# Four moves in the attention loop of a one-core decoder layer: query scalings one step later, key scalings ahead of a norm, bias additions in other steps, one gate product earlier

## Chip, cores, metric

One core of one Trainium2 chip runs the whole kernel. The time is that of the device, in microseconds (us), from the start of the program to its end; with one core it is that core's time. Three executions of the kernel before gave 779.83, 781.29 and 783.87 us, so its median is 781.29 us.

## What is computed

The reference is one decoder layer in float32 over eight sequences of 112 tokens of width 512. Three blocks follow each other, each with a layer norm ahead of it and a residual behind it. In the first block every pair of positions is masked at this length, so its softmax is uniform and its output is a mean over the sequence; the kernel does that in its head, which the change does not touch. The second block is a cross attention of 16 heads (width 32) against two key sets of one context, 257 image positions and 118 text positions; the third is a mixture of 8 experts.

```python
# block 2, per batch element b (x: 112 x 512, context: 375 x 512)
q     = rms_norm(xn @ q_w.T + q_b) * norm_q_w
k_img = rms_norm(img @ k_img_w.T + k_img_b) * norm_k_img_w      # and k for the text part
probs = softmax(q k.T / sqrt(32))                               # one softmax per key set
x     = x + (txt_x + img_x) @ o_w.T + o_b                       # o_b is the bias spoken of here
# block 3
gate, up = xn @ Wg[e], xn @ Wu[e];  h = silu(gate) * up;  out = sum_e weight[e] * (h @ Wd[e])
```

## The kernel before

Every float32 product of the projections and experts is split into high and low halves of the operands and done as three matmuls in a row (lines 305 to 307). The program has four parts in time: a head (to about 100 us), 32 attention steps (about 100 to 335 us), the first expert (to about 400 us), and seven experts whose gate and up products run by a seven-product block scheme (to the end).

An attention step n is batch element b = n // 4 and group g = n % 4 of four heads. It is written out by hand for each engine; the engines meet at semaphores. What stands in the code for one step:

- TensorE (the loop at line 727): `pv(n-1)` (line 630, its matmuls at line 642) multiplies the turned probabilities of the step before by the values; `turn(n, 0)` and `turn(n, 1)` (line 614, matmuls at line 626) transpose the probabilities of step n; `scores(n+2)` (line 600, matmuls at line 610) makes the scores of the step after next; then come one or two pieces of other work from the list STEPS (line 74) with `turn(n, 2)` between them. That other work is the keys and values of the next batch element in steps 0 to 23, and in steps 24 to 31 (the code calls them m = 0 to 7) the output projection `("o", b)` and the transposition `("t2", b)` of the normed output (line 655, matmuls at line 659). At step 30 a gate product of the first expert stands ahead of that. These pieces share two PSUM banks in turn: piece u waits until piece u-2 has been read.
- ScalarE (line 1039): the copies of the first two transposed tiles (`turned`, line 984), the softmax exponentials with row sums (`exps`, line 970), and evacuations; in steps 25 to 31 also the two activations that make a reciprocal root (`x2_root`, line 999) and the norm itself (`x2_norm`, line 1003).
- VectorE (line 1461): reciprocals of the row sums (line 1398), the addition of the projected output to X (`x2_add`, line 1420), the addition of the value bias (`diagonal`, line 1410), the row maxima (`maxima`, line 1393), the copy of the third transposed tile (`turned`, line 1404), then in steps 25 to 31 the sums of the output's norm (`x2_sums`, lines 1230 to 1425) and its finish (`x2_rstd`, line 1427, which waits for ScalarE's root), then key and query scalings (`key_norm`, lines 1283 and 1285; `q_norm`, line 1300; `q_refine` and `key_refine`, three operations at lines 1222 to 1226) and the low halves of the context (`ctx_rest`, line 1240).
- GpSimd (line 1810): squares of the keys, the scaling of the probabilities by the reciprocals (`normalise`, line 1791, operations at line 1796), squares of queries and text keys, and `add_bias` (line 1768, operation at line 1770), which adds the output bias to X for one batch element.

Who waits for whom: `scores(n)` waits for the scaled keys (`k_fin`), at b = 0 and b = 4 for the scaled queries (`q_fin`), and for all exponentials of step n-1. `turn(n, 0)` waits for `normalise(n)`. `pv(n)` waits for all three copied tiles of step n. The second half of the queries belongs to batch elements 4 to 7, so its scaled group g is first read by `scores(16 + g)`, which TensorE meets in step 14 + g. The four scalings of a batch element's keys are read by its four `scores`; for element 7 that is in steps 26 to 29.

```python
                if m >= 1:
                    x2_sums(m - 1)
                    x2_rstd(m - 1)
```

Of the kernel before, what the change touches and what calls it, by code (L numbers as in the profile page):

```python
# [15 lines left out]
C = D // P  # L16
# [3 lines left out]
N = B * G  # L20
# [49 lines left out]
UNITS += [("v0", 1), ("s", 1), ("qs", 0)] + [("q", 1, c) for c in range(C)] + [("v1", 1), ("v2", 1)]  # L70

QSTEP = 9

STEPS = [((u, b), (v, b)) for b in range(2, B - 1) for u, v in (("k0", "k1"), ("v0", "k2"), ("v1", "k3"), ("v2", "s"))]
STEPS += [((u, B - 1), (v, B - 1)) for u, v in (("k0", "k1"), ("k2", "k3"), ("v0", "s"), ("v1", "v2"))]
# [20 lines left out]
def decoder(nc, x, ctxT, ctx_txt, ctx_last, wkv, wo_attn, bo4, wkT, wkiT, wvT, wviT, wqT, woT, ob, cols,  # L96
            wg, wu, wd, wr, out):
    with ExitStack() as ctx:
# [334 lines left out]
        def _(pe):  # L433
# [238 lines left out]
            def dense(unit):  # L672

                if unit is None:
                    return
                kind, b = unit
                if kind[0] == "k":
                    keys(b, int(kind[1]))
                elif kind[0] == "v":
                    values(b, int(kind[1]))  # L680
                elif kind == "s":
                    square_sums(b)
                elif kind == "o":
                    project_out(b)
                elif kind == "t2":
                    turn_x2(b)
                else:
                    logits(b)

            def first_product(e, part, c, up):  # L690

                n, t0 = 8 * e + 4 * part + c, part * HALF
                if not up:
                    if n == 0:
                        pe.wait_ge(exp_done, 8 * N)
                        for b in range(4):
                            until_read(pe, ("t2", b))
                    if c == 0 and part == 0:
                        pe.wait_ge(e_lo_done[0], C * (e + 1))
                    if n == 4:  # L700

                        pe.wait_ge(hf_done, 1)
                    elif n > 2:
                        pe.wait_ge(hf_done, n - 1)
                elif c == 0 and part == 0:
                    pe.wait_ge(e_lo_done[1], C * (e + 1))
                wh, wl, done = (eu_hi[0], eu_lo[0], up_mm) if up else (eg_hi[0], eg_lo[0], gate_mm)
                o = unit_banks(e, part, c)[int(up)]
                for k in range(C):
                    mm = mm3(pe, ps[:, o, 0:HALF], wh[:, k, c * P:(c + 1) * P], wl[:, k, c * P:(c + 1) * P],  # L710
                             xt_hi[:, k, t0:t0 + HALF], xt_lo[:, k, t0:t0 + HALF], k == 0, k == C - 1)
                mm.then_inc(done, 1)
# [14 lines left out]
            for n in range(N):  # L727
                if n:
                    pv(n - 1)
                turn(n, 0)  # L730
                turn(n, 1)
                if n + 2 < N:
                    scores(n + 2)
                if n == QSTEP:
                    query_sums(1)
                if n == N - 2:

                    first_product(0, 0, 0, False)
                dense(STEPS[n][0])
                turn(n, 2)  # L740
                dense(STEPS[n][1])


            def down(e, part):
# [49 lines left out]
                mm.then_inc(block_mm[u], 1)  # L794


            first_product(0, 0, 1, False)
            pv(N - 1)
            first_product(0, 0, 0, True)
            turn_x2(6)  # L800
# [413 lines left out]
        def _(dve):  # L1214
# [65 lines left out]
            def key_norm(b, c):  # L1280
                o = KR[b % 3][:, c, :]
                w = col[:, NKI + c:NKI + c + 1]
                dve.scalar_tensor_tensor(o[:, 0:IMGP], o[:, 0:IMGP], w, ka[:, 0:IMGP], ALU.mult, ALU.mult).then_inc(k_fin, 1)
                w = col[:, NK + c:NK + c + 1]
                dve.scalar_tensor_tensor(o[:, IMGP:KEYS], KX[:, c, b, :], w, ka[:, IMGP:KEYS], ALU.mult, ALU.mult)\
                   .then_inc(k_fin, 1)
# [11 lines left out]
            def q_norm(h, c):  # L1298
                qf = in4(QF[:, c, h * HALF:(h + 1) * HALF])
                dve.scalar_tensor_tensor(qf, qf, qscale[:, c:c + 1], qa[h], ALU.mult, ALU.mult).then_inc(q_fin, 1)  # L1300
# [126 lines left out]
            def x2_rstd(b):  # L1427
                s = slice(b, b + 1)
                dve.wait_ge(ln2_root, b + 1)
                refine(rstd[:, s], lnr0[:, s], lna[:, s], lnx[:, s]).then_inc(dve_own, 1)  # L1430
                dve.wait_ge(dve_own, own.next())
                dve.scalar_tensor_tensor(nmr[:, s], mv[:, b, 0:1], -1.0, rstd[:, s], ALU.mult, ALU.mult).then_inc(ln2_done, 1)
# [28 lines left out]
            def attend(n):  # L1461
                b, g = divmod(n, G)
                m = n - 4 * (B - 2)
                if n + 1 < N:
                    reciprocals(n + 1)
                if m >= 1:
                    x2_add(m - 1)
                if n:
                    unit = STEPS[n - 1][1]
                    if unit and unit[0] == "s":  # L1470
                        key_mean(unit[1])
                    diagonal(n - 1)
                if n + 2 < N:
                    maxima(n + 2)
                if n == QSTEP:
                    q_mean(1)
                if m >= 6:
                    t_parts(m - 2)
                elif m >= 2:
                    xt_rest(m - 2)  # L1480
                turned(n)
                if m >= 1:
                    x2_sums(m - 1)
                    x2_rstd(m - 1)
                if n < 2:
                    key_norm(1, n + 2)
                if n == QSTEP + 2:
                    q_refine(1)
                if n - QSTEP - 2 in range(C):
                    q_norm(1, n - QSTEP - 2)  # L1490
                if b and b < B - 1:
                    if g == 0:
                        key_refine(b + 1)
                    elif g == 1:
                        key_norm(b + 1, 0)
                        key_norm(b + 1, 1)
                    elif g > 1:
                        key_norm(b + 1, g)
                if g == 2 and b + 3 < B:
                    ctx_rest(b + 3)  # L1500
                if n == N - 9:
                    for c in range(C):
                        wo_rest(c)
                elif n == N - 6:
                    dve.wait_ge(wr_hi_done, 1)
                    lo(wr_lo[:, :, 0:E], wr_raw[:, :, :], wr_hi[:, :, 0:E]).then_inc(wr_lo_done, 1)
# [190 lines left out]
        def _(pool):  # L1697
# [70 lines left out]
            def add_bias(b):  # L1768
                pool.wait_ge(xn1_done, b + 1)
                pool.tensor_tensor(X[:, b, :], X[:, b, :], ob_sb[:], ALU.add).then_inc(ob_done, 1)  # L1770
# [39 lines left out]
            def attend(n):  # L1810
                b, g = divmod(n, G)
                m = n - 4 * (B - 2)
                if b < B - 3:
                    if g == 1:
                        key_squares(b + 2, 0)
                        key_squares(b + 2, 1)
                    elif g > 1:
                        key_squares(b + 2, g)
                elif b == B - 3 and g in (1, 2):
                    key_squares(b + 2, 2 * g - 2)  # L1820
                    key_squares(b + 2, 2 * g - 1)
                if m == 0:
                    o_rest(0)
                if n + 1 < N:
                    normalise(n + 1)
                if m >= 0 and m < 6:
                    o_rest(m + 1)
                if n in (0, 3, 4, 7):
                    query_squares(1, (0, 3, 4, 7).index(n))
                if g == 0 and b + 2 in range(TB, B):  # L1830
                    if b + 2 == TB:
                        for c in range(C):
                            until_read(pool, ("kt", 1, c))
                    text_squares(KXS[:, b + 2, :], lambda c: KX[:, c, b + 2, :], ksq[:, 0:TXT])
                if m == 3 or m == 4:
                    e_rest(0, 0, m - 3, m - 2)
                elif m == 5:
                    for c in range(2, C):
                        e_rest(0, 0, c, c + 1)
                elif m >= 6:  # L1840
                    for c in range(2 * (m - 6), 2 * (m - 6) + 2):
                        e_rest(0, 1, c, c + 1)
                if n % 3 == 2 and n < N - 8:
                    if n == 2:
                        pool.wait_ge(d_ob, 16)
                    add_bias(n // 3)
                if m == 0:
                    pool.wait_ge(fill_mm, AT["v2", B - 1] + 1)
                    pool.memset(f(wr_hi[:]), 0.0).then_inc(wr_zero, 1)
                    pool.memset(f(wr_lo[:]), 0.0).then_inc(wr_zero, 1)  # L1850
# [107 lines left out]
```

## Time and profile before

| what | value |
|---|---|
| median of 3 executions | 781.29 us (779.83 to 783.87) |
| the profiled execution | 778.82 us |
| its span, first to last instruction | 776.8 us |
| mean granted TensorE clock over the span | 0.997 of full |
| busy share TensorE, VectorE, ScalarE, GpSimd | 96%, 63%, 49%, 64% |

The profiled execution is 2.47 us below the median of the three others, and its time is 2.0 us above its span. All rows below are of this one execution. A busy TensorE says that a matmul was under way, so the share does not show how fast the matmuls went; the granted clock does.

### The profile page before, as it was taken

How to read it: one execution, taken by the hardware profiler on the slowest of the kernel's cores; microseconds unless marked ns; L12 is line 12 of the kernel's file. 1: busy time of each engine (PE TensorE's matmuls, PEld its weight loads, DVE VectorE, ACT ScalarE, POOL GpSimd, SP SyncE). 2: the span in 40 equal slices, each digit the busy share in tenths (PEclk: the TensorE clock that was granted, in tenths of full speed). 3: DMA queues.
4: the chain of work that ended last, by engine and by line, in shares of the span. 5: the costliest groups of instructions: out<-in, count | busy, mean ns of one | idle time of the engine just before them, and what ended most of it. 6: DMA issues, size and time to landing. Idle time of an engine off the chain costs nothing.

```text
span 776.8 us, 12344 instructions
## 1 busy us (share of the span) xinstructions
PE 745.3 (96%) x4631; PEld 627.3 (81%) x4631; DVE 491.8 (63%) x724; ACT 382.1 (49%) x960; POOL 497.1 (64%) x408
## 2 busy tenths in 40 slices
PE   5999999999999889899999999999999999999998
PEld 4779777777777666688889889898898898898986
DVE  3678565777766688648845736647449357366463
ACT  4533668777778688736323333423334143334220
POOL 2764267786886857708398865956947758659500
PEclk9999999999999999999999999999999999999999
DMA  9721011011010111052011112131021111111102
GB/s 286 274 95 42 1 41 42 2 42 42 2 42 2 55 56 56 1 163 96 1 54 55 55 55 67 42 109 55 6 104 55 55 54 55 55 56 53 55 1 95
DMA packets 21532, 48.09 MB, mean 62 GB/s; under 512 B 2033, under 2 KB 3569, under 8 KB 20961
## 3 DMA queue, kind: packets, MB, share of 16 engines
q1 hardware_dynamic: 21472, 47.31, 18.3%
q8 instruction: 37, 0.61, 0.3%
q14 instruction: 23, 0.18, 0.1%
HBM read 43.61 MB, written 1.84 MB: 59 GB/s over the span
## 4 chain that ended last, share of the span: by engine, by line
PE 75%; DVE 11%; ACT 6%; issue 3%; DMA 2%; POOL 1%; SPq 0%; DVEq 0%; ACTq 0%; POOLq 0%
PE ps L305 23%; PE ps L307 22%; PE ps L306 22%; ACT prob L977 5%; PE ps L610 2%; PE ps L626 2%; DVE tmp L1573 2%; DMA X<-in_x 2%; DVE blk L1578 2%; DVE nmax L1393 1%; PE ps L642 1%; DVE h_lo L1218 1%; DVE u L1573 1%; POOL prob L1796 1%; DVE stats L1230 1%
## 5 line engine op out<-in xcount | busy, mean ns | idle before, releaser
L1796 POOL TENSOR_TENSOR prob<-prob,prec 112x1028 f32<-112x1028 f32 x64 | 94.2, 1494 | 38.9 <-DVE prec L1398 38.1
L977 ACT ACTIVATE prob<-ps,nmax 112x257 f32<-112x257 f32 (+1 forms) x256 | 102.9, 428 | 32.8 <-DVE nmax L1393 32.8
L1895 POOL TENSOR_TENSOR w_res<-w_raw,w_hi 128x512 fp32r<-128x512 f32 x56 | 90.8, 1633 | 31.8 <-ACT w_hi L838 31.2
L305 PE MATMUL ps<-ed_hi,h_hi 128*128 128x512 f32 x224 | 88.0, 393 | 1.1 <-DVE h_lo L1218 0.6
L1589 DVE SCALAR_TENSOR_TENSOR acc<-ps,wtok,acc 128x512 f32<-128x512 f32 x56 | 41.7, 748 | 72.7 <-PE ps L307 72.7
L306 PE MATMUL ps<-ed_lo,h_hi 128*128 128x512 f32 x224 | 87.3, 390 | 0.0
L307 PE MATMUL ps<-ed_hi,h_lo 128*128 128x512 f32 x224 | 87.2, 389 | 0.0
L306 PE MATMUL ps<-t_lo,w_hi 128*128 128x448 f32 x224 | 82.0, 366 | 0.0
L305 PE MATMUL ps<-t_hi,w_hi 128*128 128x448 f32 x224 | 81.9, 366 | 0.0
L1807 POOL TENSOR_TENSOR ed_lo<-ed_raw,ed_hi 128x512 fp32r<-128x512 f32 x32 | 40.9, 1311 | 54.3 <-ACT ed_hi L838 54.3
L1168 ACT ACTIVATE blk<-blk 128x896 f32<-128x896 f32 x28 | 26.7, 954 | 90.7 <-DVE blk L1573 90.7
L838 ACT ACTIVATE h_hi<-blk 128x896 fp32r<-128x896 f32 x28 | 26.8, 957 | 89.8 <-DVE blk L1578 89.8
L1393 DVE TENSOR_REDUCE nmax<-ps 112x4 f32<-112x1028 f32 x64 | 57.0, 933 | 14.0 <-PE ps L610 13.9
L1895 POOL TENSOR_TENSOR s_lo<-s_raw,w_hi 128x512 fp32r<-128x512 f32 x42 | 65.5, 1559 | 0.0
L306 PE MATMUL ps<-xt_lo,w_hi 128*128 128x448 f32 x168 | 61.5, 366 | 0.0
L305 PE MATMUL ps<-xt_hi,w_hi 128*128 128x448 f32 x168 | 61.5, 366 | 0.0
L838 ACT ACTIVATE w_hi<-s_raw 128x512 fp32r<-128x512 f32 x42 | 26.0, 620 | 60.5 <-POOL s_raw L1891 60.5
L977 ACT ACTIVATION_READ_ACCUMULATOR prob<-ps,nmax 112x1 f32 x256 | 55.7, 218 | 0.0
L305 PEld LDWEIGHTS ps<-ed_hi,h_hi 128*128 128x128 f32 x224 | 42.0, 188 | 12.4 <-DVE h_lo L1218 3.2
L626 PE MATMUL ps<-ident,prob 112*128 112x112 f32 (+1 forms) x384 | 49.6, 265 | 1.7 <-POOL prob L1796 1.7
L307 PEld LDWEIGHTS ps<-ed_hi,h_lo 128*128 128x128 f32 x224 | 42.1, 188 | 8.8
L306 PEld LDWEIGHTS ps<-ed_lo,h_hi 128*128 128x128 f32 x224 | 42.1, 188 | 8.5
(286 smaller groups left out, 2037.8 us busy)
## 6 DMA issues: line engine op xcount, KB each, us to landing
ed_raw<-in_wd SPq DMA_DIRECT2D x8, 1024.0 KB, 5.5
w_raw<-in_wg SPq DMA_DIRECT2D x7, 1024.0 KB, 5.5
w_raw<-in_wu SPq DMA_DIRECT2D x7, 1024.0 KB, 5.5
ctx_raw<-in_ctxT SPq DMA_DIRECT2D x8, 768.0 KB, 4.5
txt_raw<-in_ctx_txt SPq DMA_DIRECT2D x2, 944.0 KB, 6.6
X<-in_x SPq DMA_DIRECT2D x1, 1792.0 KB, 14.7
out<-acc SPq DMA_DIRECT2D x7, 256.0 KB, 2.0
wk_raw<-in_wkT SPq DMA_DIRECT2D x2, 512.0 KB, 5.3
```

The costliest lines, as they stand in the source:

```text
L305: pe.matmul(o, wh, xh, start=first, stop=False)
L306: pe.matmul(o, wh, xl, start=False, stop=False)
L307: return pe.matmul(o, wl, xh, start=False, stop=last)
L626: mm = pe.transpose(ps[0:k, 4 + t % 2, r * S:(r + 1) * S], prob[n % G][:, r, t * P:t * P + k], ident[0:S, 0:S])
L838: return act.activation(o, i, ACT.Copy)
L977: act.activation(prob[g][:, r, k0:k1], ps[0:S, r, k0:k1], ACT.Exp, bias=nmax[:, g, r, kind:kind + 1], accum_out=psums[:, g, r, kind:kind + ...
L1168: act.activation(blk[i][:], blk[i][:], ACT.Silu).then_inc(block_silu, 1)
L1393: dve.tensor_reduce(nmax[:, g, :, kind], ps[0:S, 0:R, k0:k1], AX.X, ALU.max, negate=True).then_inc(max_done, 1)
L1589: dve.scalar_tensor_tensor(acc[:, j, :], ps[:, down_bank(e, j), :], wtok[:, j, e:e + 1], acc[:, j, :], ALU.mult, ALU.add).then_inc(acc_don ...
L1796: pool.tensor_tensor(p, p, prec[:, g, :, kind:kind + 1].to_broadcast([S, R, k1 - k0]), ALU.mult)\
L1807: pool.tensor_tensor(lo[:, c0:c1, :], raw[:, c0:c1, :], f(w[:, c0:c1, :]), ALU.subtract)\
L1895: pool.tensor_tensor(results[u][i], sources[u][i], f(w_hi[u][i][:]), ALU.subtract).then_inc(w_lo_done[u], 1)
```

## The change

Nothing is added and nothing is left out; the instructions are the same and their order on three engines differs.

1. VectorE: the four scalings of the second half of the queries stand in steps 12 to 15, before in 11 to 14. `q_refine(1)` stays in step 11.
2. VectorE: in steps 25 to 31 `x2_rstd` stands behind the key scalings, before ahead of them. Key scalings stand in steps 25 (two groups), 26 and 27 (one each), so only there does the order differ.
3. GpSimd: the eight bias additions stand in steps 2, 6, 10, 11, 14, 15, 18 and 19, before in 2, 5, 8, 11, 14, 17, 20 and 23.
4. TensorE: the first expert's second gate product stands at the end of step 30, before behind step 31 and ahead of `pv(31)`.

```diff
+BIAS_STEPS = (2, 6, 10, 11, 14, 15, 18, 19)
@@ TensorE, loop over n
                 turn(n, 2)
                 dense(STEPS[n][1])
+                if n == N - 2:
+                    first_product(0, 0, 1, False)
@@
-            first_product(0, 0, 1, False)
             pv(N - 1)
             first_product(0, 0, 0, True)
@@ VectorE, attend(n)
                 if m >= 1:
                     x2_sums(m - 1)
-                    x2_rstd(m - 1)
                 if n < 2:
                     key_norm(1, n + 2)
                 if n == QSTEP + 2:
                     q_refine(1)
-                if n - QSTEP - 2 in range(C):
-                    q_norm(1, n - QSTEP - 2)
+                if n - QSTEP - 3 in range(C):
+                    q_norm(1, n - QSTEP - 3)
                 if b and b < B - 1:
...
                         key_norm(b + 1, g)
+                if m >= 1:
+                    x2_rstd(m - 1)
                 if g == 2 and b + 3 < B:
                     ctx_rest(b + 3)
@@ GpSimd, attend(n)
-                if n % 3 == 2 and n < N - 8:
-                    if n == 2:
+                if n in BIAS_STEPS:
+                    if n == BIAS_STEPS[0]:
                         pool.wait_ge(d_ob, 16)
-                    add_bias(n // 3)
+                    add_bias(BIAS_STEPS.index(n))
```

## Rows read from the trace of the kernel before

**Rows 1.** Waits of TensorE, 95 to 335 us: us in total, times, longest.

```profile
PE ps L610 <- ACT prob L977: 6.6, 16, 0.7
PE ps L659 <- ACT xn L1007: 2.2, 2, 1.5
PE ps L626 <- POOL prob L1796: 1.7, 1, 1.7
PE ps L305 <- DVE kx L1271: 1.5, 1, 1.5
PE ps L610 <- DVE KR L1285: 1.5, 1, 1.5
```

**Rows 2.** Timeline, steps 11 and 12 (start, duration, operation, [idle before it]).

```profile
189.34 0.69 DVE L1300 SCALAR_TENSOR_TENSOR QF<-QF,qscale,qsq 128x448 f32<-128x448 f32 x1
191.26 0.39 PE L305 MATMUL ps<-ctx_hi,wki_hi 128*128 128x258 f32 x1 [1.50 <-DVE kx L1271]
```

**Rows 3.** Timeline of GpSimd and VectorE, steps 5, 6 and 15.

```profile
143.19 1.29 POOL L1770 TENSOR_TENSOR X<-X,ob_sb 112x512 f32<-112x512 f32 x1
143.34 1.43 DVE L1283 SCALAR_TENSOR_TENSOR KR<-KR,col,ka 128x258 f32<-128x258 f32 x1
144.94 0.48 DVE L1283 SCALAR_TENSOR_TENSOR KR<-KR,col,ka 128x258 f32<-128x258 f32 x1
154.04 1.78 DVE L1393 TENSOR_REDUCE nmax<-ps 112x4 f32<-112x1028 f32 x2 [0.71 <-PE ps L610]
218.58 0.20 DVE L1398 RECIPROCAL prec<-psums 112x8 f32<-112x8 f32 x1 [1.29 <-ACT prob L977]
```

**Rows 4.** Timeline of GpSimd, VectorE and TensorE, steps 20 to 22.

```profile
256.87 3.06 POOL L1796 TENSOR_TENSOR prob<-prob,prec 112x1028 f32<-112x1028 f32 x2
257.12 1.98 DVE L1285 SCALAR_TENSOR_TENSOR KR<-KX,col,ka 128x118 f32<-128x118 f32 x1
259.99 0.99 PE L626 MATMUL ps<-ident,prob 112*128 112x112 f32 x8 [1.68 <-POOL prob L1796]
```

**Rows 5.** Timeline of VectorE, ScalarE and TensorE, steps 25 and 26.

```profile
287.81 0.15 DVE L1425 TENSOR_SCALAR lnx<-mv 112x1 f32<-112x1 f32 x1
289.38 0.16 DVE L1222 TENSOR_TENSOR lna<-lnr 112x1 f32<-112x1 f32 x1 [1.41 <-ACT lnr L844]
289.94 0.20 ACT L977 ACTIVATION_READ_ACCUMULATOR prob<-ps,nmax 112x1 f32 x1
290.16 0.81 ACT L1007 ACTIVATE xn<-X,nmr,rstd 112x512 f32<-112x512 f32 x1
290.44 0.33 DVE L1285 SCALAR_TENSOR_TENSOR KR<-KX,col,ka 128x118 f32<-128x118 f32 x1
290.82 0.90 PE L610 MATMUL ps<-KR,QF 32*112 32x376 f32 x8 [1.47 <-DVE KR L1285]
292.15 0.60 PE L659 MATMUL ps<-ident,xn 112*128 112x112 f32 x4 [0.42 <-DVE X L1420]
```

**Rows 6.** Timeline of the same three engines, step 27.

```profile
297.88 0.90 PE L610 MATMUL ps<-KR,QF 32*112 32x376 f32 x8 [0.35 <-ACT prob L977]
299.30 1.77 DVE L1393 TENSOR_REDUCE nmax<-ps 112x4 f32<-112x1028 f32 x2
```

**Rows 7.** Timeline of TensorE, steps 30 and 31.

```profile
318.71 0.47 PE L305 MATMUL ps<-xt_hi,eg_hi 128*128 128x448 f32 x1
321.25 0.55 PE L659 MATMUL ps<-ident,xn 112*128 112x112 f32 x4
325.81 0.79 PE L642 MATMUL ps<-pt,VR 128*32 128x112 f32 x24 [0.86 <-issue]
328.98 0.98 PE L659 MATMUL ps<-ident,xn 112*128 112x112 f32 x4 [1.47 <-ACT xn L1007]
333.78 0.79 PE L642 MATMUL ps<-pt,VR 128*32 128x112 f32 x24
```

**Rows 8.** Timeline of VectorE, step 31: the copy that `pv(31)` waits for.

```profile
332.31 0.62 DVE L1404 COPY pt<-ps 120x448 f32<-120x448 f32 x1
```

**Rows 9.** By stretch: PE, PEld, DVE, ACT, POOL busy (count), clock, DMA share, GB/s.

```profile
329.00:330.00 1.00, 1.00 (x6) 1.00 (x7) 0.00 (x0) 0.70 (x3) 1.00 (x2) 0.50 0.00 0
332.00:333.00 1.00, 1.00 (x6) 0.92 (x5) 1.00 (x4) 0.00 (x0) 0.00 (x0) 0.94 0.69 145
```

## Prediction

> **What bounds the kernel now.** The table of the page comes first: TensorE is busy for 96% of the span, the next engine for 64%, so a gain has to come from TensorE's idle time or from its clock. The waits of TensorE come next: some 16 us of them lie in the attention loop, 95 to 335 us, and after 335 us they sum to under 1 us, so whatever the loop gives back arrives whole at the end. The largest entry is 16 short waits of the scores for ScalarE's exponentials, which no part of the change addresses. The reader is to see the single long ones: 1.5 us for kx, 1.7 us for the scaled probabilities, 1.5 us for scaled keys KR, 2.2 us in two for the normed output [rows 1]. Then the timeline around each. Last the granted clock by stretch: it is full but for some 3.2 us, from about 328.85 to 332.06, where it is 0.50 (the 1.2 GHz level), behind a stretch in which TensorE twice sat idle [rows 7, 9]. A measurement of this kernel can tell about 0.5%, here 3.9 us, from no change.
>
> **Query scalings.** One scaling takes 0.69 us [rows 2]. In step 11 it stands behind the three operations of the refinement and ahead of kx, for which TensorE waits 1.50 us. Gone from there, it gives at most 0.69 us. The bound below is 0: bias additions now stand in both steps 10 and 11, and what they hold back comes back in the same queue. I take -0.3. In step 15 the scaling is new. VectorE waits there 1.29 us for ScalarE [rows 3], more than 0.69, but a bias addition is new in step 15 too. A scaling beside a bias takes 1.43 us, against 0.48 beside nothing [rows 3]: a hold of up to 0.95 us. 0.69 + 0.95 = 1.64, over the cover by 0.35. I take +0.4 (0 to +0.7), for the kx behind it is late as well.
>
> **Biases.** One is 1.29 us of GpSimd [rows 3]. In step 20 it stands between the text squares and the squares of keys, ahead of the scaling of the probabilities of step 22 (start 256.87), whose end TensorE awaits for 1.68 us [rows 4]. Gone, GpSimd starts some 1.2 us earlier. Part of that goes back, as both key scalings of VectorE then fall wholly beside the probabilities' scaling, which alternates with them: one of 0.33 us takes 1.98 there [rows 4, 5]. I take -1.1 (-0.5 to -1.7). The additions taken out of 5, 8, 17 and 23 give nothing: no wait of TensorE lies behind them. Those put into 6, 10 and 18 fall beside a key scaling with the context's low halves behind it and the row maxima behind those. The cover is VectorE's wait of 0.71 us ahead of the maxima [rows 3]; 0.95 - 0.71 = 0.24, three times, and those maxima feed exponentials for which the scores already wait. I take +0.5 (0 to +0.8). Step 19 has the slack of step 15 and no query scaling: 0. Step 14 keeps its load with another group: 0.
>
> Beside this stands a rule. The Trainium skill, page "SBUF — State Buffer", section "SBUF: two separate sides", says that VectorE with two SBUF inputs and GpSimd share a pair of ports as an exclusive lock, and that the loser is blocked for the whole instruction. By that rule alone a bias could hold VectorE for its full length, and the three steps would cost 3 x (1.29 - 0.71) = 1.7 us in place of 0.5. The trace agrees as to the kind (0.33 became 1.98 us); the sum goes by the 0.95 us of the row.
>
> **Key scalings ahead of the norm.** In step 25 the norm's sums end at 287.96, and VectorE waits 1.41 us for the root [rows 5]. Two groups of scalings are 2 x (0.48 + 0.33), less their overlap some 1.3 us, and fit into that wait. So the keys are ready at 289.3 in place of 290.7, and nothing behind is later. What is late next: the last exponentials of step 27 end at 290.14, and the scores follow such an end by some 0.14 us, at 290.28 in place of 290.82: only 0.54 of the 1.47 us come back there. The reciprocals and X then come 1.3 us earlier, so the transposition at 292.15 no longer waits for X but for xn, ready at 290.97: 291.1, and the gain is 1.03 us. In step 27 the maxima start at 299.30 without idle time, 1.42 us after the scores, where 0.96 is usual [rows 6]; a scaling of 0.65 us moved into the root's wait lets them start 0.46 us sooner. Step 28 does the same for 0.36. Sum 1.0 + 0.46 + 0.36 = 1.8; I take -1.7. The bounds are -0.5, if ScalarE's chain keeps the rest, and -2.2, all that TensorE waits for keys and X in those steps.
>
> **Gate product earlier.** It is 12 matmuls, 2.5 us [rows 7]. At the end of step 30 it fills the waits of 0.86 and 1.47 us. But the transposition at 328.98 waits for xn, whose chain (third tile's copy, sums, root, norm) does not depend on it; so it starts then, as before. And `pv(31)` waits for VectorE's copy at 332.31 [rows 8], behind work on that transposition. Nothing now covers this: TensorE ends its turning at 329.7 and sits idle until about 332.6, some 2.9 us. Time filled ahead is opened behind, and the move by itself is worth 0. What is left is the clock. Before, `pv(31)` began at 333.78, since the half clock stretched the work ahead of it; at full clock it begins at 332.6: -1.1 us. If the clock falls in the new gap for 3.2 us as before, with all of it on busy time, 1.6 us go at its lower level: -1.1 + 1.6 = +0.5. Two separate gaps made it fall once already; one gap of 2.9 us probably does too, but part of the low stretch then lies in idle time. I take 0, between the ends.
>
> **Sum.** -0.3 + 0.4 - 1.1 + 0.5 - 1.7 + 0 = -2.2 us against the profiled 778.82, which gives 776.6. That execution is 2.47 us below the median of the three. On the median it gives 781.29 - 2.2 = 779.1 us. The bounds of the terms add up to -6.8 and +1.5; all at one end is unlikely.
>
> **Rivals.**
> A, fewer falls of the clock. The three other executions are 1.0 to 5.1 us longer than the profiled one. A fall costs up to 1.6 us, and waits of 1.5 us or more stand at three more places [rows 1], two of which get shorter. If the others carry one more fall there and the change takes it away, the time is 779.1 - 1.6 = 777.5, and with the last stretch at full clock as well 776.4. For it: the spread. Against: none of those waits made the clock fall in the one execution seen. Chance 0.33.
> B, the lock between VectorE and GpSimd decides; slower than before. Five steps get a bias that had none (6, 10, 15, 18, 19). If each hold of 0.95 us reaches TensorE whole, in place of 0.9 us in all for steps 6 to 18 it is 4.75, that is 779.1 + 3.9 = 783.0. It decides from the point where the cover ahead of the maxima is gone, 0.71 us. Against: that cover is there in every step seen. Chance 0.08.
> C, ScalarE's exponentials keep the tail: the key scalings give 0.5, and 779.1 + 1.2 = 780.3. For it: they are late next in every one of these steps. Chance 0.17.
> My forecast has 0.42. That the change does nothing at all would need the keys' wait of step 26 to stay as it is; the order in VectorE's queue excludes that.
>
> **How the numbers follow.** A and the lower tail of the forecast reach under 777.4 (3.9 us below the median): 0.20 + 0.10 = 0.30, and 0.03 more for several gains at their ends: faster 0.33. Over 785.2 lies only B with a clock that falls twice: 0.03. The rest, 0.64, is within 0.5%. The range of 8 in 10 reaches from 776.0 (A with both) to 781.8 (C with a fall more); B is left out above.
>
> **What would show it.** The wait for KR is gone at step 26 and a shorter one for prob stands there; the maxima of steps 27 and 28 follow their scores by 0.96 us; the turning of step 22 waits about 0.5 us; kx waits about 1.2 us; a gap of some 2.9 us stands ahead of `pv(31)`, and the granted clock falls in or behind it. Wrong would be: that gap shorter than 2 us, waits of TensorE for prob grown at steps 8, 12, 16 or 20 by over 0.5 us each, or a longer stretch at the lower clock.

## The result and the profile after

Twelve executions of each kernel: the changed one has a median of 776.00 us (774.25 to 778.64), the kernel before 779.54 us (778.11 to 784.12). The ratio is 0.9956, with a 95% interval of 0.9941 to 0.9972: 3.4 us less, 2.2 to 4.6 (the two medians lie 3.54 us apart). That is a gain, and just under the 0.5% that was named as the bound between faster and the same. The profiled execution took 774.25 us, with a span of 772.2 us: 4.57 us less than the profiled one of before.

Waits of TensorE from 95 to 335 us, the changed kernel (us in total, times, longest); they answer to [rows 1]:

```profile
PE ps L612 <- ACT prob L980: 6.4, 14, 0.9
PE ps L644 <- issue: 2.7, 1, 2.7
PE ps L661 <- ACT xn L1010: 1.4, 3, 0.7
PE ps L307 <- DVE kx L1274: 1.2, 1, 1.2
PE ps L612 <- DVE KR L1286: 0.5, 1, 0.5
PE ps L628 <- POOL prob L1800: 0.4, 1, 0.4
```

The reader is to see that the wait of step 22 for the scaled probabilities went from 1.7 to 0.4 us, that for kx from 1.5 to 1.2, and that one new wait of 2.7 us stands ahead of a line 644, which is `pv(31)`. What was a wait for KR in step 26 is now one for prob. The wait for KR that is still listed, 0.5 us, is another one, at 218.35 us in step 16: there the scores waited 0.58 us for prob before, so it is no loss. The timeline of TensorE in the changed kernel shows where each change of pace is:

```profile
190.92 0.39 PE L307 MATMUL ps<-ctx_hi,wki_hi 128*128 128x258 f32 x1 [1.21 <-DVE kx L1274]
...
258.32 0.99 PE L628 MATMUL ps<-ident,prob 112*128 112x112 f32 x8 [0.40 <-POOL prob L1800]
...
288.62 0.90 PE L612 MATMUL ps<-KR,QF 32*112 32x376 f32 x8 [0.94 <-ACT prob L980]
289.45 0.60 PE L661 MATMUL ps<-ident,xn 112*128 112x112 f32 x4
...
295.22 0.90 PE L612 MATMUL ps<-KR,QF 32*112 32x376 f32 x8 [0.35 <-ACT prob L980]
...
325.53 0.57 PE L661 MATMUL ps<-ident,xn 112*128 112x112 f32 x4
...
329.18 0.79 PE L644 MATMUL ps<-pt,VR 128*32 128x112 f32 x24 [2.69 <-issue]
```

Each start against its fellow of before gives the time won up to that place. For kx 191.26 - 190.92 = 0.34 us [rows 2]. For step 22, 259.99 - 258.32 = 1.67 [rows 4], 1.33 more, nearly all of it the bias of step 20 (below). For the scores and the transposition of step 26, 2.20 and 2.70 [rows 5]; for the scores of step 27, 2.66 [rows 6]; for the transposition of step 31, 328.98 - 325.53 = 3.45; for `pv(31)`, 333.78 - 329.18 = 4.60 [rows 7], which stays to the end. The last 1.15 us go with the clock, which did not fall in this execution. By stretch, the changed kernel:

```profile
325.00:330.00 5.00, 2.31 (x39) 1.80 (x37) 3.56 (x11) 1.69 (x4) 2.27 (x2) 1.00 0.46 109
330.00:335.00 5.00, 5.00 (x27) 4.56 (x28) 2.32 (x10) 2.23 (x5) 1.15 (x1) 1.00 0.69 229
```

TensorE is busy for 2.31 of these 5 us, and the clock column stays at 1.00 (2.4 GHz) through both, where before it stood at 0.50 [rows 9].

### The profile page after: what moved, and what is told of

It reads as the page before. It is cut to its first block, busy times and chain, and to the rows that moved or that the text cites. A ratio compares the mean times of both kernels' runs of the same rounds, so it can differ in the third digit from the quotient of the medians.

```text
span 772.2 us, 12344 instructions
## 1 busy us (share of the span) xinstructions
PE 743.3 (96%) x4631; PEld 625.4 (81%) x4631; DVE 494.0 (64%) x724; ACT 381.9 (49%) x960; POOL 498.0 (64%) x408
## 4 chain that ended last, share of the span: by engine, by line
PE 77%; DVE 9%; ACT 6%; issue 3%; DMA 2%; POOL 1%; SPq 0%; DVEq 0%; ACTq 0%; POOLq 0%
PE ps L307 23%; PE ps L309 22%; PE ps L308 22%; ACT prob L980 5%; PE ps L612 3%; PE ps L628 3%; DVE tmp L1577 2%; DMA X<-in_x 2%; DVE blk L1582 2%; PE ps L644 1%; DVE h_lo L1221 1%; DVE u L1577 1%; POOL prob L1800 1%; DVE nmax L1396 1%; DVE stats L1233 1%
```

## The experiments

Theory 1: the three moves on VectorE and GpSimd give what their steps show, and the gate product gives nothing by itself, since the wait that it fills opens again ahead of `pv(31)`; only the clock makes it gain or lose. Theory 2: the filled waits are a gain of their own. Eleven kernels ran, one of them the changed kernel again. Starts are named by step: a step begins with the matmuls of `turn(n, 0)`. A useful measure for the end of the loop is the time from the transposition of step 30 to that of the last output (the fifth and the eighth start of the matmuls of `turn_x2`): 321.25 and 347.58 us in the kernel before.

**The changed kernel without the earlier gate product** (three_without_gate).

```diff
-                if n == N - 2:
-                    first_product(0, 0, 1, False)
...
+            first_product(0, 0, 1, False)
             pv(N - 1)
```

> The changed kernel with its second gate product put back behind step 31. Theory 1 (a filled gap opens another; only the clock differs): the waits of 0.86 and 1.47 us stand again in steps 30 and 31, the one of 2.7 us ahead of pv(31) is gone; where the granted clock is full in the profile, pv(31) begins within 0.2 us of the 329.2 us of the changed kernel; where it falls there, up to 1.2 us later. Median over many executions 0 to 1.2 us above the changed kernel. Theory 2 (the filled waits are a gain of their own): pv(31) begins 2.3 us later with the clock full, and the median is 2.3 us above the changed kernel's 776.0.

Measured: median 776.71 us (12 executions), ratio to the kernel before 0.9955 (0.9932 to 0.9979). The timeline of TensorE:

```profile
325.90 0.79 PE L644 MATMUL ps<-pt,VR 128*32 128x112 f32 x24 [0.81 <-issue]
329.07 0.57 PE L661 MATMUL ps<-ident,xn 112*128 112x112 f32 x4 [1.47 <-ACT xn L1009]
332.72 0.79 PE L644 MATMUL ps<-pt,VR 128*32 128x112 f32 x24 [0.24 <-issue]
```

This execution began step 0 2.4 us late and lost 1.1 us at step 12, where the clock fell, so starts are compared with each other. From the transposition to `pv(31)` it is 332.72 - 329.07 = 3.65 us; in the changed kernel 329.18 - 325.53 = 3.65. The same to the last digit, with 2.5 us of matmuls between them here and none there. Theory 2 wanted 2.3 us more. The idle time is 0.81 + 1.47 + 0.24 = 2.52 us here, 2.69 there. Both stretches ran at full clock. Theory 1 holds.

**The gate product alone, on the kernel before** (gate_alone).

> The kernel before with the gate product at the end of step 30 alone. Theory 1: a gap of 2.7 us ahead of pv(31), which begins at about 332.6 us against 333.78 (with the clock full); median 0 to 1.2 us below the kernel before, not more. Theory 2: 2.3 us below it. If the gap makes the clock fall often, the mean granted clock of the executions is lower than before and the median is up to 0.5 us above.

Measured: median 781.70 us against 779.57, ratio 1.0032 (1.0003 to 1.0062): slower, where theory 1 as written allowed at most 0.5 us. The mean of the granted clock over its 12 executions is 0.9944, over the 33 of the kernel before 0.9959; none of the 12 is above 0.997, and 8 are at 0.995 or lower, against 10 of 33. Its profile has the wait of 2.69 us and a mean clock of 0.91 from 320 to 340 us. It has a second fall, in step 26, a place that the edit does not touch; by stretch:

```profile
294.00:296.00 2.00, 2.00 (x6) 1.45 (x5) 1.97 (x5) 1.72 (x9) 1.71 (x2) 0.50 0.00 0
```

At like clock the move is worth nothing, or costs 0.4 us (the table further below). The slower median therefore goes with more or longer falls of the clock; where they lay in the eleven executions without a profile is not known, so that the gap alone causes them is likely and not shown. Theory 1 had the size too small.

**The gap filled** (fill_gap). The first up product goes ahead of `pv(31)`, the second ahead of the turning.

```diff
-            pv(N - 1)
             first_product(0, 0, 0, True)
-            turn_x2(6)
+            pv(N - 1)
             first_product(0, 0, 1, True)
+            turn_x2(6)
```

> The changed kernel with the first up product ahead of pv(31), and the second up product ahead of the turning of the seventh normed output. Theory 1 (the 2.7 us gap is real idle time that nothing later needs): the up product starts when GpSimd has its low halves, at 327.3 us, 0.9 us into the gap, pv(31) begins at 329.8, the output projection of the last batch element at about 334.0 in place of 335.3, and the end comes 1.0 to 1.5 us sooner at full clock; the median falls by 1.0 to 2.0 us, the more since the clock has less idle time to fall in. Rival: the chain of the last output (norm, low halves) sets the end, and nothing is gained.

Measured: median 773.74 us (10 executions), ratio 0.9921 (0.9896 to 0.9946), mean clock 0.9989. Timeline of TensorE:

```profile
326.08 0.57 PE L661 MATMUL ps<-ident,xn 112*128 112x112 f32 x4
327.87 0.47 PE L307 MATMUL ps<-xt_hi,eu_hi 128*128 128x448 f32 x1 [0.84 <-POOL eu_lo L1811]
330.53 0.79 PE L644 MATMUL ps<-pt,VR 128*32 128x112 f32 x24
333.82 0.55 PE L661 MATMUL ps<-ident,xn 112*128 112x112 f32 x4
334.57 0.46 PE L307 MATMUL ps<-wo_hi,ot_hi 128*112 128x512 f32 x1 [0.20 <-POOL ot_lo L1805]
```

The gap of 2.69 has become 0.84 us, for low halves that GpSimd has ready only then, and 0.20 for the last output's. The transposition-to-transposition time is 342.29 - 318.33 = 23.96 us, in the changed kernel 342.99 - 317.79 = 25.20: 1.24 us at full clock, within the 1.0 to 1.5 expected. The median lies 2.3 us below that of the changed kernel, which was measured at another time. The mean clock is higher, 0.9989 against 0.9968 over the twelve executions of the changed kernel, so the rest is probably falls of the clock that no longer come.

**One bias from step 11 to step 23** (bias_23).

```diff
-BIAS_STEPS = (2, 6, 10, 11, 14, 15, 18, 19)
+BIAS_STEPS = (2, 6, 10, 14, 15, 18, 19, 23)
```

> The changed kernel with the bias addition of step 11 moved to step 23. Theory A (the addition beside the refinement holds VectorE, and that is what keeps 1.21 of the 1.50 us of the wait for kx): the first operation of the refinement takes 0.7 in place of 1.64 us, the wait of TensorE for kx falls from 1.21 to about 0.3 us, and the profile ends 0.9 us sooner. Theory B (the refinement itself keeps kx late): the wait stays over 1 us. Step 23 shows no new wait in either. The median moves by less than can be told by itself.

Measured: the first operation of the refinement on VectorE, the changed kernel:

```profile
186.61 1.64 DVE L1225 TENSOR_TENSOR qsq<-KX 128x448 f32<-128x448 f32 x1
```

and in this kernel, with the wait of TensorE that follows:

```profile
186.56 0.61 DVE L1225 TENSOR_TENSOR qsq<-KX 128x448 f32<-128x448 f32 x1
...
189.85 0.39 PE L307 MATMUL ps<-ctx_hi,wki_hi 128*128 128x258 f32 x1 [0.18 <-DVE kx L1274]
```

Theory A holds: 1.64 became 0.61, the wait fell from 1.21 to 0.18 us. Step 13 starts 6.57 us after step 12 (194.04 - 187.47), in the changed kernel 7.61 (195.12 - 187.51). Step 23 takes 9.03 us, in the changed kernel 9.02: the addition costs nothing there. The median of 12, 775.69 us, tells little, as was expected; the two executions at a mean clock of 1.0 took 773.51 and 773.66 us.

**Both mends** (best) and **the changed kernel again** (after_again), measured in turn.

> Both mends in one kernel: the changed kernel with the first up product ahead of pv(31) and the bias addition of step 11 in step 23. If the two gains are independent: full-clock executions at 773.4 - 1.0 = 772.4 us, a median of 772.4 to 773.5, a mean granted clock of at least 0.998. If the wait for kx and the gap ahead of pv(31) share a cover further on, the full-clock time stays at 773.4. Against the kernel before a ratio of 0.991 to 0.992.

> The changed kernel unchanged, on the chip and in the minutes of the others of this call, as the bar for them: a median of 776 us (775.5 to 776.8), full-clock executions at 774, mean granted clock 0.997. If its gap of 2.7 us ahead of pv(31) makes the clock fall in most executions, three quarters or more show a mean clock of 0.998 or lower.

Measured: best has a median of 772.20 us over 10 executions (seven of them between 771.86 and 772.29, the others up to 778.95), ratio to the kernel before 0.990 (0.9869 to 0.9931), mean clock 0.9988. The gains are independent: in the profile of best step 13 begins 6.58 us after step 12 (bias_23: 6.57), and from transposition to transposition it is 23.96 us (fill_gap: 23.96). The changed kernel, measured beside it, has a median of 778.08 us against 780.21 of the kernel before, ratio 0.995 (0.9921 to 0.9978), and the bar of 775.5 to 776.8 was missed: 4 of its 12 executions stand at a mean clock of 0.993 and took 778.7 to 781.3 us. Its best two took 774.20 and 774.50 us. Ten of 12 are at 0.998 or lower, as expected. Its profile shows the fall behind the gap, by stretch:

```profile
328.00:330.00 2.00, 0.78 (x21) 0.82 (x24) 1.93 (x6) 0.00 (x0) 0.00 (x0) 0.84 0.96 272
330.00:332.00 2.00, 2.00 (x16) 1.54 (x8) 1.00 (x6) 1.01 (x3) 0.00 (x0) 0.50 0.78 281
332.00:334.00 2.00, 2.00 (x9) 1.77 (x9) 0.00 (x0) 0.68 (x2) 1.16 (x1) 0.81 0.57 168
```

Its transposition-to-transposition time is 344.49 - 317.82 = 26.67 us against 25.20 at full clock: a fall there costs 1.5 us.

**The key scalings alone, on the kernel before** (keys_alone).

> The kernel before with the key scalings ahead of the norm's finish alone. If the forecast's chain holds: the scores of step 26 wait 0.9 us for prob in place of 1.47 for KR, the maxima of steps 27 and 28 follow the scores by 0.96, and step 30 begins 1.8 us sooner than in the kernel before against the start of step 24. Rival: ScalarE keeps the rest, and only 0.5 us come back in all.

Measured, TensorE:

```profile
291.29 0.90 PE L610 MATMUL ps<-KR,QF 32*112 32x376 f32 x8 [0.93 <-ACT prob L977]
297.90 0.90 PE L610 MATMUL ps<-KR,QF 32*112 32x376 f32 x8 [0.38 <-ACT prob L977]
```

From the start of step 24 to that of step 30 it is 317.15 - 276.64 = 40.51 us, in the kernel before 317.90 - 275.63 = 42.27: 1.76 us, as the chain of the forecast had it (1.8), and 40.49 in the changed kernel. The rival with 0.5 is out. This is one execution, whose clock fell at step 12 and at the end of the loop but not between these two starts.

**One bias alone, from step 20 to 19** (bias20_alone). The kernel before with its additions in steps 2, 5, 8, 11, 14, 17, 19 and 23.

> The kernel before with one bias addition moved, from step 20 to step 19. If the other seven moves of the changed kernel are worth nothing: the wait of TensorE for the scaled probabilities at step 22 falls from 1.68 to 0.4 us, and step 23 starts 1.25 us sooner, as in the changed kernel. If the other moves matter (rival: the lock of GpSimd and VectorE costs in steps 6, 10, 15 and 18), this kernel gains 0.3 to 0.9 us more between steps 5 and 23 than the changed one does by its biases.

Measured: step 22 begins 261.40 - 248.15 = 13.25 us after step 20, in the changed kernel 258.32 - 245.06 = 13.26, before 259.99 - 245.45 = 14.54. From step 14 to step 20 the three take 42.21, 42.13 and 42.20 us; from step 0 to step 12, 84.39, 84.37 and 84.39. So this one move is all that the biases give, and the additions that were put into steps 6, 14, 15 and 18 cost nothing that can be seen. For the one in step 10 these stretches say nothing, since what it holds back would show between steps 12 and 13, where the clock fell in this execution; the next experiment has it.

**The query scalings back** (q_back).

> The changed kernel with the query scalings back in steps 11 to 14. If the move was worth what a scaling takes in the queue ahead of kx: the wait for kx at step 12 is 1.21 + 0.69 = 1.9 us (the bias beside the refinement stays), step 13 starts 0.6 to 0.7 us later against the start of step 12 than in the changed kernel, and steps 15 to 17 take no less time. If the scaling in step 15 costs something (forecast 0.4 us), steps 15 to 17 take that much less here.

Measured, the wait of TensorE for kx:

```profile
191.75 0.39 PE L307 MATMUL ps<-ctx_hi,wki_hi 128*128 128x258 f32 x1 [1.80 <-DVE kx L1274]
```

Step 13 begins 195.95 - 187.74 = 8.21 us after step 12 against 7.61, 0.60 more; steps 15 and 16 take 224.23 - 211.02 = 13.21 us against 223.38 - 210.23 = 13.15. The move gives 0.60 us in step 11 and costs nothing in step 15. This kernel has the query scalings of the kernel before and the biases of the changed one. The kernel before waits 1.50 us for kx and takes 195.45 - 187.56 = 7.89 us, so the biases in steps 10 and 11 cost 0.3 us there. The addition beside the refinement stood in step 11 already; the first operation of the refinement took 1.33 us then and takes 1.64 with another addition in step 10.

**The gate product and its filling on the kernel before** (before_gate_filled), and **the best kernel without them** (mended_without_gate).

> The kernel before with the earlier gate product and with the first up product ahead of pv(31), nothing else. If the earlier gate product is only worth something when what is behind it fills the gap that it opens: 1.3 us below the kernel before at full clock, and a median 1.5 to 3 us below it, where the same without the up product was 2.1 us above. Rival: the pair gains nothing without the other edits (median within 0.5 us of the kernel before).

> The best kernel so far without its two gate edits (second gate product back behind step 31, up products back), so with the key, query and bias moves and the bias of step 11 in step 23. If the gap ahead of kx at step 12 is a place where the clock falls: fewer low executions than with the bias in step 11 (median 776.7), a median of 774.5 to 775.5. Against the best kernel (772.2): 1.2 us above at full clock, and 2 to 3 us at the median, since the waits of 0.8 and 1.5 us in steps 30 and 31 still let the clock fall in most executions.

Measured: before_gate_filled has a median of 778.71 us against 778.88, ratio 0.9993 (0.9981 to 1.0005). By the median the rival holds. The profile says otherwise of the place itself: 349.61 - 325.64 = 23.97 us from transposition to transposition, against 26.33 in the kernel before. The profiled execution lost elsewhere, 3.4 us in the head and 1.5 us at step 12, where the clock fell; this kernel keeps the wait for kx of 1.5 us. Why the median shows so little of it in 12 executions is not settled. mended_without_gate has a median of 774.48 us (9 executions), ratio 0.9953 (0.9936 to 0.997), mean clock 0.9981; its profile shows 346.77 - 321.61 = 25.16 us. Against the best kernel that is 2.3 us at the median, measured at another time and on another chip, and 1.20 at full clock in the profiles. The expectation that the clock falls in most of its executions was missed: five of the nine have a mean clock of 1.0.

**What the clock did, over all profiles.** The transposition-to-transposition times fall into clear groups:

| end of the loop | full clock | clock fell there |
|---|---|---|
| gate product behind step 31 (before) | 25.07, 25.16 | 26.27, 26.31, 26.33 |
| gate product in step 30 (the change) | 25.20 | 26.66, 26.67, 26.67, 26.72 |
| gate product in step 30, gap filled | 23.96, 23.96, 23.97 | none |

## Why the prediction was right or wrong

It named no difference beyond 0.5% as likeliest and -2.2 us; measured are -3.4 (2.2 to 4.6). The absolute forecast of 779.1 us was taken from a median of three executions that lay 1.75 us above the median of twelve. The measured 776.0 is the lower bound of the stated range itself, and the gain is under half a microsecond short of the bound of 0.5%, so that both came out as forecast is in part luck. The bounds of the terms, as they are stated, add up to -5.7 and +1.0, not to -6.8 and +1.5. In the profiled execution, where it can be read term by term:

- Query scaling out of step 11: forecast -0.3, measured 0.34 us won at kx, of which 0.05 stood there at the start of step 12. Rightly reasoned: 0.60 come from the scaling, and 0.3 go back because with biases in both steps 10 and 11 the refinement is held longer, 1.64 us in place of 1.33 (q_back). Without a bias beside it, it takes 0.61 (bias_23).
- Query scaling into step 15: forecast +0.4, measured 0. This term was mis-sized. By the sum, 0.69 and a hold of 0.95 overran the cover of 1.29 by 0.35 us and TensorE paid for it. The timeline of VectorE in the changed kernel:

```profile
215.96 0.94 DVE L1303 SCALAR_TENSOR_TENSOR QF<-QF,qscale,qsq 128x448 f32<-128x448 f32 x1
216.83 1.49 DVE L1286 SCALAR_TENSOR_TENSOR KR<-KR,col,ka 128x258 f32<-128x258 f32 x1
...
218.49 0.19 DVE L1401 RECIPROCAL prec<-psums 112x8 f32<-112x8 f32 x1
```

  The reciprocals come 218.49 - 210.23 = 8.26 us after the start of step 15, before 218.58 - 210.49 = 8.09 [rows 3]. The wait that stood there is used up and overrun by 0.17 us, half of what was forecast, and none of it reaches TensorE: step 17 begins 13.15 us after step 15, before 13.24.
- Bias out of step 20: forecast -1.1, measured -1.3 (bias20_alone: 1.29).
- Biases into 6, 10 and 18: forecast +0.5 at the row maxima, measured 0 there (what step 10 costs is in the first term). Mis-sized the same way: the hold is 1.17 - 0.48 = 0.69 us there, not the 0.95 of step 5, and the cover is 0.71. Rows of the changed kernel, step 6, GpSimd and VectorE:

```profile
150.17 1.29 POOL L1774 TENSOR_TENSOR X<-X,ob_sb 112x512 f32<-112x512 f32 x1
150.57 1.17 DVE L1286 SCALAR_TENSOR_TENSOR KR<-KR,col,ka 128x258 f32<-128x258 f32 x1
...
153.99 1.23 DVE L1396 TENSOR_REDUCE nmax<-ps 112x4 f32<-112x1028 f32 x1
```

  The maxima start at 153.99 (before 154.04) with no wait ahead of them: the cover is gone and the path is where it was. The size of a hold follows what the bias still has to run when the scaling starts. Here the bias ends at 151.46 and the scaling starts at 150.57, so 0.89 us are left and the hold is 0.69; in step 5 of the kernel before 1.14 are left and the hold is 0.95 [rows 3]. The Trainium skill ("SBUF — State Buffer", "SBUF: two separate sides") says that the operation that starts first keeps the shared ports for its whole instruction and the other one is blocked. The trace agrees with that; the 1.7 us which the forecast made of it took every hold as a full bias of 1.29 us, and the longest one beside a bias in the rows here is 1.03 (1.64 in place of 0.61).
- Key scalings ahead of the norm: forecast -1.7 with 0.54 at the first wait and 1.03 at the transposition; measured 0.53, 1.03 and 1.78 in all. The maxima of steps 27 and 28 follow their scores by 0.95 us, as was said (0.96). What the two steps give can be read at the scores of steps 28 and 29, 304.93 - 301.82 = 3.11 and 311.88 - 308.42 = 3.46 us earlier, against 2.66 at step 27: 0.45 and 0.35 more, forecast 0.46 and 0.36. The rival by which ScalarE keeps the rest (C) is out.
- The gate product: forecast that the gap is closed in front and opened behind, 2.9 us long. Measured 2.69 us, and 3.65 us to `pv(31)` in either order. That a fall of the clock would be seen there was wrong for this execution. The clock term was taken as 0 because a fall was held likely; in this execution none came, so that the term was at its lower end, -1.15. Over many executions it is not that: of five profiles with the gap four show the fall, and the kernel before with this move alone is slower by the median (gate_alone).

The terms without the clock add up to -3.45 us in the profile, the start won at the last transposition of step 31, and the medians lie 3.4 to 3.5 apart. So the median gain needs no help from the clock. Against the forecast of -2.2 the difference is the two terms taken as +0.4 and +0.5 that are 0, and 0.2 more from step 20.

Rival A, that the change takes away a fall, is neither shown nor refuted. The places exist: the clock fell at step 12 in four of the ten profiles that wait there 1.2 us or more for kx (three_without_gate, bias20_alone, keys_alone, before_gate_filled) and in none of the three that wait 0.2 us; it fell at step 26 in one of the four kernels that keep the wait for KR (gate_alone) and in none of the nine without it. That is too few to tell. Three of the four that fell at step 12 had come late out of the head, so the head may have a part in it. By the medians A was not needed: the median of the changed kernel lies 1.75 us above its profile with the clock at full; that of the kernel before lies 0.72 above a profile which had lost 1.15 to the clock, 1.87 in all. Rival B, the lock as the main cost, is refuted by the unchanged steps 0 to 12 and 14 to 20; the 0.3 us behind step 11 are all that the added biases cost.

## What to carry to other kernels

Before an in-order engine is given work to fill a wait, ask what ends that wait: if the chain does not hang on the filler, the start behind it stays and the cover is missing further on, here 2.3 us in front for 2.7 behind. Fill the second place too, with work whose operands are ready (the up product: 1.2 us at full clock; on the kernel before the pair gained nothing that its median shows), or leave the first alone. A move behind a wait that an engine has anyway (the key scalings in the wait for the root) is worth what is late next, and that can be followed row by row, to 0.1 us in this case. Where gains of about 1 us are sought, compare starts of the same steps in two profiles; medians of a dozen executions hid them. Compare the same steps only where the clock was full in both.

## What had not been expected of the hardware

The granted clock falls at short waits, and not in every execution: behind waits of 0.32 and 1.52 us with 0.9 us of small matmuls between them at step 12 (keys_alone, TensorE, then by stretch):

```profile
188.76 0.90 PE L610 MATMUL ps<-KR,QF 32*112 32x376 f32 x8 [0.32 <-ACT prob L977]
191.18 0.42 PE L305 MATMUL ps<-ctx_hi,wki_hi 128*128 128x258 f32 x1 [1.52 <-DVE kx L1271]
```

```profile
190.00:192.00 2.00, 0.82 (x4) 0.82 (x5) 2.00 (x6) 0.81 (x2) 1.21 (x1) 0.85 0.22 92
192.00:194.00 2.00, 2.00 (x12) 2.00 (x11) 1.06 (x2) 0.23 (x1) 1.98 (x3) 0.50 0.03 8
194.00:196.00 2.00, 2.00 (x16) 2.00 (x14) 1.25 (x3) 1.93 (x9) 1.71 (x4) 0.80 0.00 0
```

Step 13 then begins 9.47 us after step 12 in place of 7.89, so this fall costs 1.6 us; 0.5 of it come back in the next step, 7.30 us long in place of 7.80, since the scores there no longer wait for ScalarE. The kernel before met the same two waits with the clock full. In the head, which the change does not touch, the profiles differ by up to 5 us: step 0 begins between 103.0 and 103.5 us in eight of the thirteen and at 108.21 in that of the best kernel, where TensorE waited 3.97 us up to 29.26 us and ran at a clock of 0.60 and 0.54 from 30 to 34 us. That accounts for the excess of this profiled execution, 777.08 us against a median of 772.20. The one profile with a mean clock of 0.993, that of bias20_alone with 780.30 us, has all three falls: in each of the stretches 20 to 30, 190 to 200 and 330 to 340 us its granted clock is 0.83.

The wait in the head begins with a load. ScalarE, the changed kernel and then the best one:

```profile
20.99 1.92 ACT L841 ACTIVATE wki_hi<-wki_raw 128x2048 fp32r<-128x2048 f32 x1 [1.04 <-DMA wki_raw<-in_wkiT]
24.80 1.91 ACT L841 ACTIVATE wki_hi<-wki_raw 128x2048 fp32r<-128x2048 f32 x1 [3.96 <-DMA wki_raw<-in_wkiT]
```

The image key weights came 3.81 us later; the text keys (KX) that TensorE waits for stand behind them in ScalarE's queue, and TensorE's matmul starts 29.26 - 25.49 = 3.77 us later. The load took 19.2 us from issue to landing in place of 16.4, and its issue came 0.9 us later. Why the same load takes longer in some executions stays open.
